# Weight block maxima crossed by TensorE instead of by GpSimd's all-reduce, in a gated attention and soft-expert kernel on eight cores

**Profile.** How to read it: one execution, slowest core, us unless ns; L and a number is a source line. 1 busy time by engine, 2 the same in 40 slices (tenths; PEclk the granted TensorE clock), 3 DMA queues, 4 the chain that set the end, 5 groups by cost and what they waited for, 6 DMA issues and landing times.

```text
span 244.5 us, 2684 instructions; the slowest of 8 cores (239.6 to 244.5 us)
## 1 busy us (share of the span) xinstructions
PE 175.4 (72%) x854; PEld 143.1 (59%) x854; DVE 150.7 (62%) x294; ACT 102.0 (42%) x218; POOL 116.4 (48%) x126
## 2 busy tenths in 40 slices
PE   0000000068288988998999999998999989999993
PEld 0000000046065766886888878777888868888772
DVE  2050000899997998678147989675471866668622
ACT  2060001446806523723119386852149532566320
POOL 1010200969837947757005757693308843332670
PEclk9999999999659999998898999999999999999999
DMA  7989400000000000200360240183011021111222
GB/s 161 285 300 356 100 0 0 0 0 3 1 0 0 0 3 9 77 0 8 143 200 0 42 177 0 50 204 93 0 44 46 0 86 43 47 43 43 61 70 86
DMA packets 6237, 16.98 MB, mean 69 GB/s; under 512 B 1088, under 2 KB 1088, under 8 KB 5200
## 3 DMA queue, kind: packets, MB, share of 16 engines
q1 hardware_dynamic: 6224, 16.81, 23.0%
HBM read 16.29 MB, written 0.52 MB: 69 GB/s over the span
## 4 chain that ended last, share of the span: by engine, by line
PE 33%; DVE 27%; issue 21%; ACT 8%; POOL 6%; DMA 3%; POOLq 1%; ACTq 0%; DVEq 0%
PE bank_logits L1027 12%; PE bank_acc L1027 7%; DVE wT_lo L763 4%; DVE wts_lo L300 3%; PE bank_turn L1027 2%; DVE rows L306 2%; PE bank_acc L1082 2%; PE bank_slots L1140 2%; ACT mu_squares L578 2%; PE bank_turn L1125 2%; ACT wts_hi L565 2%; DVE wts_hi L838 2%; DMA w_raw<-w 1%; DVE rows L821 1%; DMA rows<-ctx_w 1%
## 5 line engine op out<-in xcount | busy, mean ns | idle before, releaser
L1082 PE MATMUL bank_acc<-wT_hi 128*128 128x512 f32 x28 | 12.5, 626 | 51.2 <-ACT wT_hi L538 51.2
L1082 PEld LDWEIGHTS bank_acc<-wT_hi 128*128 128x128 f32 x28 | 9.0, 329 | 53.5 <-issue 51.2
L432 POOL TENSOR_SCALAR w_hi<-w_raw 128x512 fp32r<-128x512 f32 x16 | 10.6, 665 | 37.1 <-PE bank_acc L1027 36.3
L1027 PE MATMUL bank_logits<-uT_hi,wts_hi 128*128 128x512 f32 x56 | 22.8, 406 | 1.7 <-DVE wts_lo L300 1.3
L522 ACT ACTIVATE rows<-rows,quant 128x128 f32<-128x128 f32 x24 | 7.6, 389 | 36.7 <-DVE quant L739 30.8
L1027 PE MATMUL bank_logits<-uT_hi,wts_lo 128*128 128x512 f32 x56 | 22.2, 396 | 0.0
L1027 PE MATMUL bank_logits<-uT_lo,wts_hi 128*128 128x512 f32 x56 | 22.1, 395 | 0.0
L434 POOL TENSOR_TENSOR w_lo<-w_raw,w_hi 128x512 fp32r<-128x512 f32 x16 | 21.1, 1317 | 1.3
L294 POOL TENSOR_TENSOR wts_lo<-wts_raw,wts_hi 128x512 fp32r<-128x512 f32 x15 | 20.2, 1360 | 1.8 <-ACT wts_hi L565 1.8
L418 POOL TENSOR_TENSOR mu_squares<-mu_squares 128x1024 f32<-128x1024 f32 x4 | 9.6, 2398 | 20.7 <-ACT mu_squares L578 20.7
L608 ACT ACTIVATE e_hi<-bank_turn 128x512 fp32r<-128x512 f32 x16 | 9.5, 593 | 22.6 <-PE bank_turn L1125 22.5
(11 more groups left out here) (188 smaller groups left out, 525.7 us busy)
## 6 DMA issues: line engine op xcount, KB each, us to landing
wts_raw<-w SPq DMA_DIRECT2D x4, 1024.0 KB, 11.0
wts_raw<-mu SPq DMA_DIRECT2D x4, 1024.0 KB, 7.6
w_raw<-w SPq DMA_DIRECT2D x16, 256.0 KB, 2.7
rows<-ctx_w SPq DMA_DIRECT2D x4, 256.0 KB, 4.5
b_bc<-b SPq DMA_DIRECT2D x4, 256.0 KB, 11.3
x_own<-x SPq DMA_DIRECT2D x2, 256.0 KB, 6.3
x_rest<-x SPq DMA_DIRECT2D x2, 256.0 KB, 6.3
out<-x_own SPq DMA_DIRECT2D x2, 256.0 KB, 2.1
```

The source lines that it names most:

```text
L432: nc.gpsimd.tensor_scalar(w2_hi[:, e % W2_SLOTS, :], w2_raw[:, e % 2, :], 1.0, 1.0, ALU.mult, ALU.mult).then_inc(w2_hi_done, 1)
L1027: ins = nc.tensor.matmul(dst, a, c, start=start and n == 0, stop=stop and n == len(passes) - 1, skip_group_check=not check)
L1082: nc.tensor.matmul(bank["acc0"][:, :], wT_hi[:, 0, 0:P], wT_hi[:, 0, :], start=True, stop=True)
```

**Timings so far.**

| | before |
|---|---|
| time, median of 3 runs | 245.72 us (245.41 to 247.72) |
| span of the profiled execution | 244.5 us on core 1; 239.6 to 244.5 over the cores |
| PE, DVE, ACT, POOL busy | 175.4, 150.7, 102.0, 116.4 us |
| granted TensorE clock, mean | 0.963 on core 1 |
| HBM read, written | 16.29 MB, 0.52 MB |

**Reference program.**

```python
def quant_dequant_weight_128x128(w):
    E, N, K = w.shape
    wb = w.reshape(E, N // BLK, BLK, K // BLK, BLK)
    amax = jnp.max(jnp.abs(wb), axis=(2, 4), keepdims=True)
    safe = jnp.maximum(amax, W_EPS)
    q = (wb * (FP8_MAX / safe)).astype(jnp.float8_e4m3fn)
    return (q.astype(jnp.float32) * (safe / FP8_MAX)).reshape(E, N, K)
...
def _L0_xattn_ref(x, weight):
    xq = quant_dequant_act_1x128(x)
    wq = quant_dequant_weight_128x128(weight)
    return jnp.einsum('emk,enk->emn', xq, wq)
...
x = x + jnp.tanh(g_xattn[0]) * _L0_xattn_ref(_layernorm(x), ctx_2048)
x = x + jnp.tanh(g_ffn[0]) * _L0_ffn_ref(_layernorm(x), gamma, beta, mu, scale, W1, b1, W2, b2)
```

**Patch.** The four `partition_all_reduce` instructions go. Once all four tiles' column maxima are there, TensorE transposes them (128 x 16 to 16 x 128), VectorE takes the row maximum and multiplies a 16 x 16 identity by it, TensorE multiplies that diagonal by ones so that all 128 partitions hold the 16 maxima, and VectorE makes all factors at once. The lists of VectorE and GpSimd are put in another order at their start, and the semaphore of the weights' factors is one step for all tiles.

```diff
         def wait_scale(engine, n):
             if n < NT:
-                engine.wait_ge(w_scale_done, n + 1)
+                engine.wait_ge(w_scale_done, 1)
...
-            def reduce_weights(t):
-                pool.wait_ge(w_amax_done, t + 1)
-                nc.gpsimd.partition_all_reduce(amax_all[:, t, :], amax[:, t, :], P, bass.bass_isa.ReduceOp.max).then_inc(w_amax_all, 1)
...
             c.then(nc.gpsimd.memset(ones[:, :], 1.0))
-            reduce_weights(0)
-            reduce_weights(1)
-            reduce_weights(2)
+            root(0, 0, x_var_done, x_rstd_done)
             scale_rows(pool, nc.gpsimd, 1)
-            reduce_weights(3)
-            root(0, 0, x_var_done, x_rstd_done)
             add_magic(pool, nc.gpsimd, 0)
...
-            def w_scale(t):
-                dve.wait_ge(w_amax_all, t + 1)
-                link.then(nc.vector.tensor_scalar(dequant[:, t, :], amax_all[:, t, :], W_EPS, 1.0 / FP8_MAX, ALU.max, ALU.mult))
-                nc.vector.reciprocal(quant[:, t, :], dequant[:, t, :]).then_inc(w_scale_done, 1)
+            def w_block_max():
+                dve.wait_ge(w_amax_turned, 1)
+                nc.vector.tensor_reduce(block_amax[:, :], bank["logits"][0:NT * KD, 0:P], AX_X, ALU.max).then_inc(block_max_done, 1)
+                dve.wait_ge(block_max_done, 1)
+                dve.wait_ge(consts_done, 2)
+                nc.vector.tensor_scalar(block_diag[:, :], ident[0:NT * KD, 0:NT * KD], block_amax[:, :], None, ALU.mult).then_inc(block_diag_done, 1)
+
+            def w_scale():
+                dve.wait_ge(w_amax_spread, 1)
+                spread_amax = bank["slots1"][:, 0:NT * KD].rearrange("p (t k) -> p t k", k=KD)
+                link.then(nc.vector.tensor_scalar(dequant[:, 0:NT, :], spread_amax, W_EPS, 1.0 / FP8_MAX, ALU.max, ALU.mult))
+                nc.vector.reciprocal(quant[:, 0:NT, :], dequant[:, 0:NT, :]).then_inc(w_scale_done, 1)
...
             w_amax(0)
             w_amax(1)
-            w_scale(0)
             w_amax(2)
-            w_scale(1)
             w_amax(3)
-            w_scale(2)
+            x_stats(0)
+            w_block_max()
+            w_scale()
+            x_norm(dve, nc.vector, 0)
+            x_scale(0)
             mask_exponents(0)
-            x_stats(0)
             make_magic(dve, nc.vector, 0)
             mask_exponents(1)
-            w_scale(3)
-            x_norm(dve, nc.vector, 0)
             make_magic(dve, nc.vector, 1)
-            x_scale(0)
             mask_exponents(3)
...
+            def spread_weight_amax():
+
+                pe.wait_ge(w_amax_done, NT)
+                nc.tensor.transpose(bank["logits"][0:NT * KD, 0:P], amax[:, 0:NT, :].rearrange("p t k -> p (t k)"), ident[:, :]).then_inc(w_amax_turned, 1)
+                pe.wait_ge(block_diag_done, 1)
+                nc.tensor.matmul(bank["slots1"][:, 0:NT * KD], ones[0:NT * KD, :], block_diag[:, :], start=True, stop=True).then_inc(w_amax_spread, 1)
...
             pe.wait_ge(consts_done, 4)
+            spread_weight_amax()
             warm_up(8)
```

More of the change, by code:

```diff
@@ L79, in flamingo_half @@
         amax = sb("amax", [P, 2 * NT, KD])
-        amax_all = sb("amax_all", [P, NT, KD])
+        block_amax = sb("block_amax", [NT * KD, 1])
+        block_diag = sb("block_diag", [NT * KD, NT * KD])
         dequant = sb("dequant", [P, 2 * NT, KD])
@@ L166, in flamingo_half @@
         consts_done, tanh_done, shift_done = sem("consts_done"), sem("tanh_done"), sem("shift_done")
-        w_amax_done, w_amax_all = sem("w_amax_done"), sem("w_amax_all")
+        w_amax_done, w_amax_turned = sem("w_amax_done"), sem("w_amax_turned")
+        block_max_done, block_diag_done, w_amax_spread = sem("block_max_done"), sem("block_diag_done"), sem("w_amax_spread")
         x_sum_done, x_mean_done, x_spread_done = sem("x_sum_done"), sem("x_mean_done"), sem("x_spread_done")
```

**Estimate beforehand.** GpSimd's turns were taken to bound the kernel until 43 us. x tile 0's scaling moves from 46.78 to 11.3 + 3.8 + 1.6 + 0.8 = 17.5 us, saving 29.3: 245.7 - 29.3 = 216.4 us, range 212 to 222.

**Outcome.** Run time went down by 11.7%.

| | before | after |
|---|---|---|
| time, median of 4 runs | 246.08 us (245.41 to 247.72) | 217.0 us (216.14 to 217.73) |
| ratio after/before, 95% interval | | 0.883 (0.879 to 0.887) |
| span of the profiled execution | 244.5 us | 215.9 us (core 4) |
| PE, DVE, ACT, POOL busy | 175.4, 150.7, 102.0, 116.4 us | 173.7, 150.7, 101.5, 115.6 us |

The kernel is 29 us faster.

The account below looks back on a forecast made before the run.

Parts of the forecast that it names:

- one pattern: On GpSimd before: idle gaps without releaser of 10.53, 13.81, 6.02 and 6.65 us where work changes kind; all expected to go.
- The strongest rival: On GpSimd: gaps belong to taking up any work after a rest, all stay, hops add 1.5 us, 247 us; slower 0.02.
- guess at what fills a gap: On GpSimd: something loaded at each switch between custom and plain instructions, fitting the order 10.53, 13.81, 6.02, 6.65 us.
- The gap ascribed to the loads: GpSimd's longest gap, 13.81 us before the plain scaling, ended at 28.32 us with the loads; if theirs, some 231 us.
- the arrival of the data: At the front: first x tile, issued behind four weight tiles, lands 6.3 us after issue, near 9 us; statistics about 1 us.
- a chain of short hops: New crossing: reduction, diagonal, product with ones and two scale steps, five or six hops of 0.17 us and more with hand-overs.
- the work that ScalarE used to do inside the gaps: Before x tile 0's scaling: three weight tiles at 1.28 us each, two row sums at 0.8, a square pass at 0.8.
- this 31 us: At the kernel's front: 31 us, of which the prediction said not all comes back; 29.3 us was booked.
- The rest as a block: Behind x tile 0's scaling: same queues, matmuls shift as a block, TensorE still warms up just ahead; no further change.

**Why the prediction was right.**

The forecast was 216.4 us and the time is 217.0. The main cause of the gain: in the kernel before, each time GpSimd's work changes between its custom instruction (`partition_all_reduce`) and plain ones, it stands idle for 6 to 14 us. There are four such changes ahead of the first normalization, 37.0 us in all (10.53 + 13.81 + 6.02 + 6.65), and the kernel after has none of them. With the all-reduce replaced by a plain copy and nothing else altered, which leaves out the crossing of the partitions, the kernel took 214.03 and 214.67 us against 244.0 on the same chip: the whole gain, without TensorE and without a new order.

**The cause of the gaps.** The prediction read it from one pattern: idle time that no engine ends ("issue"), only where the kind of work changes, although the all-reduces run only 0.4 us. That held. The trace of before has a configuration change in GpSimd's queue at 2.1, 14.5, 30.0 and 36.1 us, where the gaps start (one more, at 1.3 us ahead of the identity, has only 0.50 us of idle time). Putting the four all-reduces side by side, which leaves two changes, took 12.3 us off. The strongest rival, that GpSimd is slow to take up any work after a rest, is refuted: in the kernel after it rests 9.90 us and starts 0.16 us after the statistics end (11.64 to 11.80). The prediction's guess at what fills a gap, something loaded at each switch, stays open: the profile shows no transfer that goes with the changes, with 6237 DMA packets in the kernel before and as many in the kernel after. That loads lengthen the gaps fits the guess but doesn't show it.

**The gap ascribed to the loads.** The prediction gave 231 us if the longest gap, 13.81 us, were the loads' doing. The loads did have a hand in it: with the bulk loads held back it was 7.46 us. But they only lengthen a kind change. With no change to lengthen, nothing of it is left: with plain copies in place of the all-reduces the scaling started 0.12 us after the copy ahead of it, under the same loads. So 231 us needed the loads to make the gap alone, and they don't.

**What comes back of the 37 us.** The prediction let GpSimd's gaps be replaced by the arrival of the data, a chain of short hops, and the work that ScalarE used to do inside the gaps, and so came to 29.3 us rather than all. This was the step that made the number good: the power on GpSimd that makes x tile 0's reciprocal root moved by 31.0 us (42.78 to 11.80; the prediction has this 31 us without its working), but ScalarE's scaling of x tile 0 by only 28.05 (46.78 to 18.73), and the span by 28.6. In the new chain of waits (start, duration, work) the front is the load of x tile 0, then its statistics and the factors, and then ScalarE:

```profile
2.58 7.94 DMA x_own<-x
10.54 0.70 DVE stat L722
...
12.99 0.26 DVE quant L741
13.28 2.45 ACT rows L516 x8
15.72 1.23 ACT scrap L546 x4
16.95 1.17 ACT rows L516 x4
18.11 0.71 ACT scrap L551 x2
```

**Two terms were off and partly cancelled.** The weights' factors were forecast for 11.3 us and came at 13.24. Some 1.5 us of that is x tile 0, taken to land 6.3 us after its issue; it took 7.94, and the factors waited behind its statistics in VectorE's list. The other 0.4 us is the short hops, put at 1.3 us and measured at 1.7. ScalarE's work was put at 6.2 us (3.8 + 1.6 + 0.8) and took 5.45 (13.28 to 18.73): three tiles 3.5, two sums 1.2, the square pass 0.7. A sum was counted as 0.8 us, but the trace of before already has two of them starting 0.61 us apart (16.42 and 17.03 us). Together x tile 0 was scaled at 18.73 us instead of 17.5, 1.2 us late. The late landing is a matter of the slowest core: on the other seven the scaling starts at 16.77 to 17.57 us, about where it was forecast. Why that core's load took longer was not measured, and the sum had no term for the slowest of eight cores.

**The rest as a block.** The matmuls and everything behind x tile 0's scaling were taken to shift unchanged. They did: 197.72 us before and 197.17 after, at a granted clock of 0.95 in both. This 0.55 us took back part of the 1.2 us. That the total came within 0.6 us is therefore luck in part; the four runs themselves lie 1.6 us apart (216.14 to 217.73).

**What the new crossing costs.** With the old order of the lists, the kernel with the crossing took 216.74 to 217.21 us, and the one with plain copies and no crossing 214.03 and 214.67 on the same chip. So the crossing by TensorE costs some 2.7 us (217.09 - 214.35, the medians), with x tile 0 scaled at 17.80 us with it and at 15.34 without on the slowest cores; how this divides between its instructions and the wait of all factors for the fourth weight tile was not measured. The Trainium skill, page "GPSIMD Engine Reference", section "Engine selection", puts a reduction along the partitions on GpSimd. The traces here disagree for maxima of 128 x 16: TensorE's two steps run 0.37 and 0.61 us, while the four all-reduces brought 37.0 us of idle time with them. The Trainium skill, page "GPSIMD Engine Reference", section "Cross-partition — where GPSIMD wins", says that TensorE's way goes through PSUM; by the trace, VectorE reads both products from there in 0.27 and 0.17 us.

**What to carry to other kernels.**

On GpSimd, count changes of kind, not custom instructions: idle time that ends with "issue" beside a cheap custom instruction is the mark, and each change on the critical path cost 5.6 us or more here. A configuration change in the queue is not the mark by itself, since one of them had no gap. If the custom instruction can't go, put its uses side by side (12.3 us here) or let the change run while the engine would wait for loads anyway. When a long wait goes, don't book all of it: list what the other engines did inside it, and when the data land; here that turned 37 us into 29. Read such a step on all cores before explaining it from the slowest one: 18.73 us on that core was 16.77 to 17.57 us on the other seven.

**What the runs showed of the hardware.**

- With the DMA engines idle or nearly so, a change from plain work to the all-reduce took 5.62 to 6.28 us over the eight cores, and one back to plain work 6.65 to 7.64 us. On the slowest cores these are 5.67, 5.88 and 6.02 us, and 6.65, 7.34 and 7.46 us.
- Loads lengthen it: toward the all-reduce 9.4 to 11.0 us beside the first tiles' loads (10.0 to 10.5 us on the slowest cores), back to plain work 11.9 to 14.8 us beside the bulk loads in the kernel before, and 8.4 to 15.6 us with the four all-reduces side by side. How loads and the change meet was not tried.
- The idle time runs from the change on and beside a wait for data, not behind it, so a change ahead of such a wait is free as far as the wait reaches: with one all-reduce ahead of all loads the change back to plain work added nothing to waits of 9.46 to 11.12 us for the statistics.
- Resting costs GpSimd nothing that can be seen here: with no change ahead of it, it started 0.16 us after the data it had waited 9.90 us for.
